# Weights of the second 32 experts loaded during the expert stage, in eight groups, in a fused attention and mixture-of-experts kernel

### What does this kernel compute?

```python
def attention(q, k, v):                       # q = layernorm(x), k = v = context
    scaled = einsum('bsd,bse->bde', q, k) / sqrt(256)
    return einsum('bde,bse->bsd', softmax(scaled, axis=1), v)

x = x + attention(layernorm(x), context, context)
xf = layernorm(x).reshape(2048, 256)
probs = softmax(xf @ router_weight)           # 64 experts
topw, topi = top_k(probs, 8); topw /= topw.sum(-1)
xe[e, slot] = xf[token]                       # at most 128 tokens of each expert
h = silu(xe @ gate[e]) * (xe @ up[e])         # 256 -> 96
ye = h @ down[e]                              # 96 -> 256
out[token] += ye[e, slot] * weight            # summed over the experts of a token
return x + out
```

### Which lines change?

In the token stage each tile now loads a group of 2 experts instead of 4, experts 0 to 31 in all, and the first group is issued behind the first tile's step, no longer two groups ahead of it. Experts 32 to 63 are loaded in eight groups of 4, a group each time that three more expert results have been copied out of the accumulator, beginning with the first. TensorE waits for a late group just before its first expert. For this its loop over the experts is written out step by step; the other engines keep theirs.

```diff
--- before.py
+++ after.py
@@ -19,9 +19,11 @@
 XRING = 8
 LEAD = 7
 SUMS = 2
-GROUP = 4
-GROUPS = EXPERTS // GROUP
-AHEAD = 2
+EARLY = EXPERTS // 2
+GROUP = EARLY // TILES
+LATE = 4
+LATES = (EXPERTS - EARLY) // LATE
+LATE_STEP = 3
 EPS = 1e-5
 KEY = TOKENS
 
@@ -163,6 +165,7 @@
         tok_loaded = [sem(f"tok_loaded{r}") for r in range(RING)]
         wr_loaded = sem("wr_loaded")
         weights_loaded = sem("weights_loaded")
+        late_loaded = [sem(f"late_loaded{j}") for j in range(LATES)]
         zeros_set = sem("zeros_set")
         zeros_stored = sem("zeros_stored")
         x1_stored = [sem(f"x1_stored{r}") for r in range(2)]
@@ -267,9 +270,6 @@
                              zeros[:, 0:D].unsqueeze(1).broadcast_to([P, TOKENS // P + 1, D])
                              ).then_inc(zeros_stored, 16)
 
-            for g in range(AHEAD):
-                weights(g)
-
             def step(t, r, more):
 
                 keep(t, r)
@@ -280,17 +280,23 @@
 
             for t in range(RING):
                 step(t, t, True)
-                weights(t + AHEAD)
+                weights(t)
             sp.wait_ge(zeros_stored, 16 * (SUMS + 1))
             with sp.Fori(RING, TILES - RING - UNROLL + 1, UNROLL) as base:
                 for u in range(UNROLL):
                     step(base + u, u, True)
-                    weights(base + u + AHEAD)
+                    weights(base + u)
             for t in range(TILES - RING, TILES):
                 step(t, t % RING, False)
-                if t + AHEAD < GROUPS:
-                    weights(t + AHEAD)
+                weights(t)
             publish(TILES - 1, (TILES - 1) % RING)
+
+            for j in range(LATES):
+
+                sp.wait_ge(ye_copied, LATE_STEP * j + 1)
+                e = EARLY + j * LATE
+                sp.dma_start(wgu_sb[:, e:e + LATE, :], wgu[:, e:e + LATE, :]).then_inc(late_loaded[j], 16)
+                sp.dma_start(wd_sb[:, e:e + LATE, :], wd[:, e:e + LATE, :]).then_inc(late_loaded[j], 16)
 
 
             sp_last = [s.rearrange("(p a) d -> p (a d)", p=P) for s in (a[0:TOKENS, :] for a in sums)]
@@ -712,9 +718,11 @@
 
             steps(pe, step, {2: constants})
 
-            pe.wait_ge(weights_loaded, 16 * 2 * GROUPS)
+            pe.wait_ge(weights_loaded, 16 * 2 * TILES)
 
             def step_e(s, u, ok):
+                if s - 1 >= EARLY and s - 1 < EXPERTS and (s - 1) % LATE == 0:
+                    pe.wait_ge(late_loaded[(s - 1 - EARLY) // LATE], 32)
                 if ok(3):
 
                     e, a = s - 3, (u - 3) % 2
@@ -748,7 +756,8 @@
                                        start=(c == 0), stop=(c == DC - 1))
                     mm.then_inc(gu_ready, 1)
 
-            run(pe, step_e)
+            for s in range(EXPERTS + 3):
+                step_e(s, s % XRING, lambda lag: 0 <= s - lag < EXPERTS)
 
 
 CONSTS = 10
```

### What did one profiled run look like?

The page is one execution under the profiler, slowest core; times in us unless marked ns, Lnnn a source line. Parts: engine busy times, 40 slices in busy tenths (PEclk is TensorE's granted clock), DMA queues, the critical chain, the costliest instruction groups (busy, mean ns, idle before and its releaser), DMA issues.

```text
span 366.6 us, 5220 instructions
## 1 busy us (share of the span) xinstructions
PE 234.1 (64%) x1104; PEld 150.9 (41%) x1104; DVE 136.8 (37%) x528; ACT 126.0 (34%) x418; POOL 219.8 (60%) x272
## 2 busy tenths in 40 slices
PE   2546998999999644986655666666565666662000
PEld 2223565556556344864333334444333434441000
DVE  2717878778777660321111111111111111111023
ACT  2525765666566322532222222222222222222000
POOL 6405434533543307788888888888888888886300
PEclk9865556555555555899999999999999999999555
DMA  7998778878867213555555555555555555555878
GB/s 231 354 295 273 238 258 272 265 245 281 282 197 254 75 36 107 97 92 91 94 90 93 95 97 97 92 89 91 94 91 93 95 97 97 92 84 59 225 189 315
DMA packets 29392, 57.83 MB, mean 158 GB/s; under 512 B 3776, under 2 KB 18624, under 8 KB 29376
## 3 DMA queue, kind: packets, MB, share of 16 engines
q1 hardware_dynamic: 17088, 38.77, 32.8%
q0 software_dynamic: 12288, 18.88, 30.7%
HBM read 39.91 MB, written 17.73 MB: 157 GB/s over the span
## 4 chain that ended last, share of the span: by engine, by line
POOL 27%; issue 23%; DMA 20%; PE 14%; DVE 9%; ACT 5%; SPq 1%; DVEq 0%; POOLq 0%; ACTq 0%
DMA sum<-tok_sb,index 12%; POOL sum L396 8%; POOL probs L384 7%; PE ps L649 7%; POOL row L384 6%; DMA tok_sb<-in_tok 5%; POOL rstd L317 3%; PE ps L658 3%; ACT row L584 2%; DMA wgu_sb<-sum 2%; DVE stats L456 1%; PE ps L636 1%; POOL shift L320 1%; DVE stats L442 1%; DMA probs<-table,index 1%
## 5 line engine op out<-in xcount | busy, mean ns | idle before, releaser
L396 POOL DMA_INDIRECT sum<-tok_sb,index x64 | 100.8, 1575 | 26.9 <-issue 17.4
L612 ACT ACTIVATE tok_sb<-ps 128x256 f32<-128x256 f32 x64 | 24.5, 383 | 133.8 <-DMA sum<-tok_sb,index 131.7
L746 PE MATMUL ps<-wgu_sb,probs 128*128 (+1 forms) x256 | 59.8, 358 | 0.1
L746 PEld LDWEIGHTS ps<-wgu_sb,probs 128*128 128x128 f32 x256 | 41.6, 196 | 8.9 <-issue 8.4
L315 POOL TENSOR_SCALAR ve<-mv 128x1 f32<-128x1 f32 x32 | 6.3, 197 | 59.7 <-DVE mv L465 57.4
L384 POOL DMA_INDIRECT probs<-table,index x32 | 31.7, 992 | 14.4 <-issue 8.5
L723 PE MATMUL ps<-wd_sb,tok_sb 96*128 (+1 forms) x128 | 40.1, 395 | 0.4 <-DVE tok_sb L535 0.4
L384 POOL DMA_INDIRECT row<-table,index x32 | 31.4, 982 | 9.7 <-issue 8.5
L636 PE MATMUL ps<-xn,tok_sb 64*128 64x256 f32 x128 | 31.9, 651 | 6.9 <-ACT xn L599 6.9
L732 PE MATMUL ps<-ident,probs 128*128 128x128 f32 x64 | 14.7, 314 | 33.8 <-DMA probs<-table,index 33.8
L541 DVE SCALAR_TENSOR_TENSOR tok_sb<-ps,probs,tok_sb 128x96 f32<-128x96 f32 x32 | 10.2, 318 | 68.9 <-ACT tok_sb L622 68.9
(11 more groups left out here) (77 smaller groups left out, 363.4 us busy)
## 6 DMA issues: line engine op xcount, KB each, us to landing
wgu_sb<-in_wgu SPq DMA_DIRECT2D x16, 768.0 KB, 5.0
tok_sb<-in_tok SPq DMA_DIRECT2D x16, 384.0 KB, 3.7
wd_sb<-in_wd SPq DMA_DIRECT2D x16, 384.0 KB, 5.6
wgu_sb<-sum SPq DMA_DIRECT2D x16, 256.0 KB, 5.7
table<-row SPq DMA_DIRECT2D x16, 160.0 KB, 1.8
sum<-wgu_sb SPq DMA_DIRECT2D x1, 2176.0 KB, 11.8
sum<-x SPq DMA_DIRECT2D x16, 128.0 KB, 3.5
out_x<-wgu_sb SPq DMA_DIRECT2D x8, 256.0 KB, 4.2
```

The costliest lines, as they stand in the source:

```text
L396: pool.indirect_dma_start(sums[n], bass.IndirectOffsetOnAxis(ap=index[:, e:e + 1], axis=0), ye[:, e % RING, :], None, compute_op=ALU.add). ...
L612: act.activation(ye[:, r, :], ye_ps(a), ACT.Copy).then_inc(ye_copied, 1)
L746: mm = pe.matmul(gu_ps(a), xeT[:, a, c * P:(c + 1) * P], wgu_sb[:, bass.ds(e, 1), c * 2 * INNER:(c + 1) * 2 * INNER], start=(c == 0), stop ...
```

### How long did it take before?

| | |
|---|---|
| time, median of 3 runs | 366.16 us (364.14 to 367.24) |
| span of the profiled execution | 366.6 us |
| TensorE (matmul) busy | 234.1 us, 64% |
| GpSimd busy | 219.8 us, 60% |
| VectorE busy | 136.8 us, 37% |
| ScalarE busy | 126.0 us, 34% |
| DMA | 57.83 MB, mean 158 GB/s |
| first and last scatter start | 148.5 and 346.1 us |

### What happened to the run time?

Run time went up by 1.1%.

The changed kernel takes 369.8 us (median of 4 runs, 369.24 to 371.88) against 365.83 us (4 runs, 364.14 to 367.24) for the kernel before. The ratio is 1.0109, 95% interval 1.0059 to 1.0160: about 4 us slower. The prediction was 362 us, faster. All ratios here leave out slow executions, those over 1.5% above the fastest of their kernel; the medians keep them.

What follows compares the result with a forecast made beforehand. The prediction took the token stage to be bound by the fifth tile's token load, then TensorE, and the expert stage by GpSimd's scatters. It summed 366.2 - 8 (token stage) + 4 (scatter stalls) = 362 us, range 353 to 371.

Steps and rivals of the forecast that it cites:

- this path and its condition: Expert stage: late loads can hurt a scatter's landing, 5.37 us where two periods leave 6.35.
- the size of the stall: Expert stage: GpSimd stalls 0.5 us per late group, up to 2.5, eight times: +4 us.
- one flight of 5.53 us: End of kernel before: a scatter beside the sum's loads flew 5.53 us, 1.7 us more.
- the 4 us for which it reckoned a group would fill all DMA engines: Expert stage: a 1.15 MB late group takes some 4 us of all DMA engines, meeting one or two scatters.
- a slack of 1.0 us: Expert stage: a scatter's 1.58 us of GpSimd plus 3.79 us of flight against two periods' 6.35 us.
- -8 us: Token stage: sum of the fifth tile's earlier token load and 1 us for the clock.
- the 6 to 7 us: Token stage: saved on the fifth tile's 10.47 us token load once the two early weight groups are gone.
- the halved traffic brings nothing: Token stage, behind the fifth tile's load: halving weight traffic gains nothing more, unless the clock stays up.
- The extra 1 us: Token stage: 1 us added to the gain in case the shorter gap keeps the clock up for a while.
- Runs at TensorE's pace: Token stage behind the fifth tile's load: TensorE sets the pace, busy 38.81 of 40 us at the lower clock.
- TensorE's side of the expert stage: Expert stage: TensorE has slack, so its unrolled loop and its waits for late groups cost nothing.

### Why was the prediction wrong?

**The main cause.** The changed kernel is 4 us slower because the weights loaded during the expert stage cost about 9.5 us there and the earlier end of the token stage gives back only about 5.5 us. With the late loads taken away and all else kept, the kernel took 361.89 us against 367.23 us for the kernel before, a ratio of 0.985; with them the ratio is 1.0109.

**How they cost it.** GpSimd issues a scatter every 3.17 us, and each waits for the one two back, which adds to the same sum. A scatter alone lands 3.8 us after its start and releases the next 0.75 us later, 1.8 us before it is due. Beside a group of 1.15 MB it lands after 6.3 to 8.1 us, and GpSimd stands still for the excess: nine stalls, 10.8 us, all while late groups are in flight. The prediction named this path and its condition. It is confirmed by taking the loads away (no stall left, 197.8 us from first to last scatter instead of 207.6 us). How the same bytes are cut sets the size: in groups of 2, 4 and 8 experts the stalls sum to 6.1, 10.8 and 17.4 us.

**The step that failed: the size of the stall.** The prediction put it at 0.5 us a group, +4 us in all. It was 10.8 us over eight groups, 1.35 us each. The estimate came from one flight of 5.53 us near the end of the kernel, beside the loads of the sums. Those are issued one by one as 256 KB transfers, the first of them 1.2 us after that scatter had started; a late group is one transfer of 768 KB and one of 384 KB, with rows three times as long for gate and up as the 2 KB rows of the sums. Around the sampled flight, at 340 to 345 us of the kernel before, the DMA share was 0.68; beside a late group, at 166 to 171 us of the changed kernel, it was 1.02, and the flights there were up to 8.07 us. The mean share of 0.81 over the whole stretch hides this. The prediction had the better number at hand, the 4 us for which it reckoned a group would fill all DMA engines. As an estimate, a flight of 3.8 us made later by the whole group is 7.8 us, and less the 5.6 us that fit into two periods it gives a stall of 2.2 us for a scatter that meets all of it. The longest stall measured was 2.0 us; most are shorter, and nine of them came from eight groups. Why a scatter falls behind by so much is not settled. The Trainium skill, "DMA: Bandwidth & Descriptors", section "Queues, rings and completion order", says that a DMA engine takes turns between the queues that have work, a whole packet at a time. Fewer stalls with rows of 1,536 bytes instead of 6,144 (5.2 us instead of 10.8 us, 364.34 us in all) agree with that, but the slower issue of those loads would also do it, and no run separates the two.

**A second error, which happened to help.** The prediction added GpSimd's 1.58 us to a flight of 3.79 us and found a slack of 1.0 us. The row of the chain starts with the scatter's own instruction, so the 3.8 us already hold the 1.58 us. What had been left out is the 0.75 us from the landing to the next start. The slack is 1.8 us. With the right slack and the flight of 5.53 us the prediction would have had no stall at all, and would have been further off.

**The token stage: right in kind, some 2 us too large.** -8 us was forecast. The timed runs give -5.5 us (late loads taken away) and -6.1 us (the kernel before with only the two early groups put behind the first tile's step: 360.98 us, ratio 0.9833). The mechanism held: the fifth tile's tokens no longer wait, and the idle stretch of TensorE at 23 to 30 us, 6.6 us long, is gone. Where the clock was nearly the same, 0.50 for most of the stage, in the kernel before and in the changed kernel without its late loads, the last tile's x1 was stored at 124.37 and at 118.29 us. These 6.1 us are the 6 to 7 us that the prediction took off for the load. That the halved traffic brings nothing also held: with all 64 experts loaded in the stage, the last tile's x1 was stored at 115.2 us, and with 32 at 115.3 us, at nearly the same clock.

The extra 1 us, for a clock that stays up, came in some executions and not in others. At 20 to 34 us, without the early groups (busy us and instructions of the engines; the last three figures are the granted clock, the DMA share and GB/s):

```profile
20.00:34.00 14.00, 11.05 (x62) 6.61 (x60) 10.89 (x46) 9.47 (x34) 5.95 (x16) 0.96 0.51 153
```

```profile
20.00:34.00 14.00, 13.08 (x58) 7.42 (x54) 10.40 (x43) 9.16 (x32) 5.95 (x16) 0.50 0.50 147
```

The first is the changed kernel, with a granted clock of 0.96 (mostly the upper one, 2.4 GHz), the second the changed kernel without its late loads, at 0.50. Their token stages are the same program. The ninth tile's x1 was stored at 69.21 and 70.18 us, the last one's, after another stretch of the upper clock in the first, at 115.29 and 118.29 us, and the first scatter started at 138.8 and 142.4 us. So of the 9.7 us by which the first scatter moved in the changed kernel's trace, about 6 are the load's and the rest goes with the clock. "Runs at TensorE's pace", read from 38.81 busy us in 40 at the lower clock, was right only in part: at twice the clock a tile became shorter, but by 0.4 us of 6.5 at the second to fourth tile and by 1.1 us of 6.6 at the last one, and from the sixth to the thirteenth tile, for the most part at the lower clock, both kernels took 7.1 us.

**TensorE's side of the expert stage: as forecast.** Its loop written out alone gave a ratio of 0.9993, and the gate and up matmuls had 0.0 us of idle time at the late groups' first use. Its granted clock was 0.76 at 140 to 212 us, against 0.97 with the late loads taken away, while it waited for gathered rows (up to 4.2 us). That followed the stalls and did not cause them: the 10th result was copied at 162.82 us, and its scatter left at 172.58 us, 0.76 us behind the landing of the 8th.

### What carries over to other kernels?

Before a bulk load is moved into a stage with a spare DMA share, look for a small transfer there whose landing something waits for, and compare its slack (here 1.8 us of a 6.35 us cycle) with how much later it lands beside a whole burst; the mean share says nothing of this. If the load must go there, cut it small: at equal bytes, groups of 8, 4 and 2 experts cost 17.4, 10.8 and 6.1 us of stalls, and groups of 4 loaded expert by expert 5.2 us. Whether the shorter bursts or the shorter rows do it, no run here separates. And look first at the order of issue where a queue is full: here the whole gain came from not putting two groups ahead of one tile's tokens, and that alone, with nothing moved to the expert stage, made the kernel 1.7% faster.

### What did the runs show of the hardware?

- An accumulating indirect scatter of 128 rows of 1 KB landed 3.8 us after the start of its instruction when alone, in 6.3 to 8.1 us beside 1.15 MB loaded from another queue, and in up to 10.4 us beside 2.3 MB.
- TensorE was granted 0.50 at 60 to 80 us of the changed kernel with 19.12 of 20 us busy, and 1.00 at 200 to 250 us of the kernel before with 30.86 of 50 us busy. A high busy share did not go with the high clock here.
- One and the same token stage was granted 0.96 or 0.50 at 20 to 34 us in two executions, and its last tile's x1 was stored at 115.29 or 118.29 us.
- Over 19 runs of the kernel before the granted clock, averaged over the execution, was between 0.77 and 0.96. The five runs with 0.85 or more took 366.8 us on average, the other 14 took 367.2 us. So this average says little of the time.
